# Layer two of a graph kernel with four sets of output banks, sums two blocks behind, and its eleventh row normalised by VectorE

### Which function is being tuned?

```python
edge_index = jnp.stack([src, dst])          # 100000 nodes, x is 100000 x 128 f32
h = jnp.maximum(_layernorm(x, axis=-1), 0.0)
x = x + _L0_gnn_ref(h, edge_index, ...)     # h @ W_self.T + b_self + mean over edges of (h[col] @ W_neigh.T + b_neigh)
h = jnp.maximum(_layernorm(x, axis=-1), 0.0)
x = x + _L1_gnn_ref(h, edge_index)          # relu(segment_sum(h[src] * dis[src] * dis[dst], dst)), dis = deg ** -0.5
return x
```

### Which lines change?

Layer two's ring goes from nine slots to eight, its sets of banks, `H`, `SEL` and `Y` from three to four, and a lot of staged indices from three blocks to four. The fourth set of banks is made of `p_O[1]` and `p_c`; TensorE writes both once before layer two starts, and ScalarE waits for that before it first writes them. VectorE's final sum, and the load and store that follow it, come two blocks behind TensorE in place of one. The eleventh row (the third gathered one) is normalised by VectorE in place of ScalarE, in two operations: multiply and add ahead of the statistics, and the maximum with zero behind them. TensorE and GpSimd wait for that row by a semaphore of its own. `H[1]` now holds three rows per set. Two semaphores of the setup are merged into one.

```diff
@@ -38,13 +38,13 @@
 HALF = 32
 XW = 132
 SLOTS = 64
-RING = (10, 9)
+RING = (10, 8)
 EARLY = 6
-HR = (2, 3)
+HR = (2, 4)
 HT = 5
 BANKS = 5
-LOT = (5, 3)
-LAG = (3, 1)
+LOT = (5, 4)
+LAG = (3, 2)
 MID = 7
 GATHER_AHEAD = 6
 STATS_AHEAD = 4
...
@@ -247,8 +247,9 @@
         factor = sb("factor", [P, max(RING), ROWS])
         shift = sb("shift", [P, max(RING), ROWS])
 
-        HW = [HR[l] * ROWS * D for l in range(2)]
-        H = [work[:, 0:HW[l]].rearrange("p (a b c) -> p a b c", a=HR[l], b=ROWS) for l in range(2)]
+        KEPT = (ROWS, DRAWS)
+        HW = [HR[l] * KEPT[l] * D for l in range(2)]
+        H = [work[:, 0:HW[l]].rearrange("p (a b c) -> p a b c", a=HR[l], b=KEPT[l]) for l in range(2)]
         SW = [HR[l] * PAIRS * P for l in range(2)]
         SEL = [work[:, HW[l]:HW[l] + SW[l]].rearrange("p (a b c) -> p a b c", a=HR[l], b=PAIRS) for l in range(2)]
 
...
@@ -317,8 +318,8 @@
 
             return p_O[(2 * off + g) % BANKS]
 
-        outs1 = ((p_O[0], p_O[2]), (p_O[3], p_O[4]), p_T)
         banks_dis = (p_O[1], p_c)
+        outs1 = ((p_O[0], p_O[2]), (p_O[3], p_O[4]), p_T, banks_dis)
 
         def found(b):
 
...
@@ -572,9 +572,8 @@
                 if not first(i, RING[l]):
                     pool.wait_ge(h_ready[l], 2 * (i - RING[l]) + 2)
                     pool.sem_inc(idx_seen[l], 1)
-                    if l == 0:
-                        pool.wait_ge(row_ready, i - RING[0] + 1)
-                        pool.sem_inc(idx_seen[0], 1)
+                    pool.wait_ge(row_ready[l], i - RING[l] + 1)
+                    pool.sem_inc(idx_seen[l], 1)
                 pool.wait_ge(idx_staged[l], turn * (RING[l] // LOT[l]) + off // LOT[l] + 1)
                 pool.sem_inc(idx_seen[l], 1)
 
...
@@ -726,13 +725,18 @@
                         act.wait_ge((aT_ps, agg_ready)[l], i - HR[l] + 1)
                         if l == 1:
                             act.wait_ge(y_ready[1], i - HR[1] + 1)
+                if l == 1 and first(i, HR[1]) and i == HR[1] - 1:
+                    act.wait_ge(s_disT, 2)
                 for r in rows:
-                    o = H[l][:, y, r, :]
-                    if l == 1 and r < BT:
+                    if l == 0:
+                        o = H[0][:, y, r, :]
+                    elif r >= BT:
+                        o = H[1][:, y, r - BT, :]
+                    else:
                         o = outs1[y][r % 2][:, P * (r // 2):P * (r // 2) + P]
                     last = nc.scalar.activation(o, row(l, s, r), ACT.Relu,
                                                 bias=shift[:, s, r:r + 1], scale=scale[:, s, r:r + 1])
-                    if r in (BT - 1, (ROWS - 2, ROWS1 - 1)[l]):
+                    if r in (BT - 1, (ROWS, ROWS1)[l] - 2):
                         last.then_inc(h_ready[l], 1)
 
             def spill_h(turn, off, g):
...
@@ -783,7 +787,7 @@
                 if there(1, turn, off + 2):
                     root(1, turn, off + 2)
                 if there(1, turn, off + 1):
-                    normalise(1, turn, off + 1, range(0, ROWS1))
+                    normalise(1, turn, off + 1, range(0, ROWS1 - 1))
 
             schedule(0, act, step0)
             act.wait_ge(s_disT, 1)
...
@@ -950,6 +954,7 @@
                 if not there(1, turn, off):
                     return
                 pe.wait_ge(h_ready[1], 2 * i + 2)
+                pe.wait_ge(row_ready[1], i + 1)
                 pe.wait_ge(sel_ready[1], i + 1)
 
                 for half in range(2):
...
@@ -960,13 +965,17 @@
                         for g in range(2):
                             q = slice(HALF * (2 * half + g), HALF * (2 * half + g) + HALF)
                             last = nc.tensor.matmul(outs1[p][g][:, P * col:P * col + P], SEL[1][q, p, part_of, :],
-                                                    H[1][q, p, BT + draw, :], start=False,
+                                                    H[1][q, p, draw, :], start=False,
                                                     stop=(half == 1 and part_of == 3), skip_group_check=True)
                 last.then_inc(agg_ready, 1)
 
             schedule(0, pe, step0)
 
             def fast():
+
+                pe.wait_ge(s_disl, 1)
+                nc.tensor.matmul(p_O[1][:, :], ones3[:, :], bias3[:, :], start=True, stop=True)
+                nc.tensor.matmul(p_c[:, :], ones3[:, :], bias3[:, :], start=True, stop=True).then_inc(s_disT, 1)
                 schedule(1, pe, step1)
 
             def general():
...
@@ -1393,6 +1402,22 @@
                 dve.wait_ge(aT_ps, i + 1)
                 V.reciprocal(rc[:, off % 2, :], p_c[:, 0:BT]).then_inc(counts_read, 1)
 
+            def scale_row(turn, off):
+
+                i, s, _ = place(1, turn, off)
+                r = ROWS1 - 1
+                dve.wait_ge(norm_ready[1], i + 1)
+                if not first(i, HR[1]):
+                    dve.wait_ge(agg_ready, i - HR[1] + 1)
+                V.tensor_scalar(H[1][:, off % HR[1], r - BT, :], row(1, s, r), scale[:, s, r:r + 1], shift[:, s, r:r + 1],
+                                ALU.mult, ALU.add).then_inc(row_scaled[1], 1)
+
+            def relu_row(turn, off):
+                i, _, _ = place(1, turn, off)
+                h = H[1][:, off % HR[1], DRAWS - 1, :]
+                dve.wait_ge(row_scaled[1], i + 1)
+                V.tensor_scalar(h, h, 0.0, None, ALU.max).then_inc(row_ready[1], 1)
+
             def finish1(turn, off, g):
 
                 i, s, _ = place(1, turn, off)
...
@@ -1442,20 +1467,24 @@
                         inverse(0, turn, i)
 
             def step1(turn, off):
+                if there(1, turn, off + 1):
+                    scale_row(turn, off + 1)
                 if there(1, turn, off + 3):
                     stats(1, turn, off + 3)
+                if there(1, turn, off + 1):
+                    relu_row(turn, off + 1)
                 if there(1, turn, off + 2):
                     inverse(1, turn, off + 2)
-                if there(1, turn, off - 1):
-                    finish1(turn, off - 1, 0)
+                if there(1, turn, off - 2):
+                    finish1(turn, off - 2, 0)
                 if there(1, turn, off + 2):
                     scales1(turn, off + 2)
                 if there(1, turn, off + SHIFT_AHEAD):
                     shifts(1, turn, off + SHIFT_AHEAD)
                 if there(1, turn, off + 1):
                     select(1, turn, off + 1)
-                if there(1, turn, off - 1):
-                    finish1(turn, off - 1, 1)
+                if there(1, turn, off - 2):
+                    finish1(turn, off - 2, 1)
 
             schedule(0, dve, step0)
 
```

More of the change, by code:

```diff
@@ L367, in gnn @@
         s_tab = sem("group_tables_ready")
-        s_pad = sem("table_end_cleared")
+        s_pad = sem("bias_rows_and_table_end_cleared")
         s_held = sem("links_held")
@@ L376, in gnn @@
         s_flag = sem("flag_ready")
-        s_blank = sem("bias_rows_blank")
         x_loaded = [sem(f"x_loaded{s}") for s in range(max(RING))]
@@ L389, in gnn @@
         norm_ready = [sem(f"norm_ready{l}") for l in range(2)]
-        row_scaled = sem("last_row_scaled")
-        row_ready = sem("last_row_ready")
+        row_scaled = [sem(f"last_row_scaled{l}") for l in range(2)]
+        row_ready = [sem(f"last_row_ready{l}") for l in range(2)]
         sel_ready = [sem(f"sel_ready{l}") for l in range(2)]
@@ L460, in _ @@
             sp.wait_ge(s_bpart, 3)
-            sp.wait_ge(s_blank, 1)
+            sp.wait_ge(s_pad, 1)
             for k in range(3):
@@ L553, in _ @@
                            allow_small_or_imprecise_dtypes=True).then_inc(s_const, 1)
-            pool.wait_ge(s_pad, 1)
+            pool.wait_ge(s_pad, 2)
             def stage(l, turn, off):
@@ L591, in last_row @@
                 nc.gpsimd.tensor_scalar(h, row(0, s, r), scale[:, s, r:r + 1], shift[:, s, r:r + 1],
-                                        ALU.mult, ALU.add).then_inc(row_scaled, 1)
-                pool.wait_ge(row_scaled, i + 1)
+                                        ALU.mult, ALU.add).then_inc(row_scaled[0], 1)
+                pool.wait_ge(row_scaled[0], i + 1)
                 pool.sem_inc(idx_seen[0], 1)
-                nc.gpsimd.tensor_scalar(h, h, 0.0, None, ALU.max).then_inc(row_ready, 1)
+                nc.gpsimd.tensor_scalar(h, h, 0.0, None, ALU.max).then_inc(row_ready[0], 1)
             def factors(turn, off):
@@ L862, in aggregate @@
                 pe.wait_ge(h_ready[0], 2 * i + 2)
-                pe.wait_ge(row_ready, i + 1)
+                pe.wait_ge(row_ready[0], i + 1)
                 pe.wait_ge(sel_ready[0], i + 1)
@@ L1041, in _ @@
             V.memset(eps[:, :], EPS)
-            V.memset(bias3[:, :], 0.0).then_inc(s_blank, 1)
+            V.memset(bias3[:, :], 0.0).then_inc(s_pad, 1)
             def point(n):
```

### What did one profiled run look like?

The page is one execution under the profiler, slowest core; times in us unless marked ns, Lnnn a source line. Parts: engine busy times, 40 slices in busy tenths (PEclk is TensorE's granted clock), DMA queues, the critical chain, the costliest instruction groups (busy, mean ns, idle before and its releaser), DMA issues.

```text
span 1184.7 us, 30272 instructions
## 1 busy us (share of the span) xinstructions
PE 1052.0 (89%) x9309; PEld 955.6 (81%) x9406; DVE 1056.4 (89%) x3040; ACT 1082.7 (91%) x2871; POOL 865.2 (73%) x1151
## 2 busy tenths in 40 slices
PE   1388999999999999999899993799999999999998
PEld 1377999999988989989799893678878888788786
DVE  7779989989989989989898863899999999999995
ACT  2378999999999999999899991999999999999997
POOL 4767777777777777777777723888888888888870
PEclk9689999999999999999999997555555555555555
DMA  6325766767666676667676626699999999999983
GB/s 208 120 69 162 211 197 206 221 189 215 191 212 189 195 212 190 215 190 212 171 215 187 197 110 237 180 299 294 283 288 290 276 291 287 284 288 285 286 279 126
DMA packets 82231, 259.39 MB, mean 219 GB/s; under 512 B 19986, under 2 KB 20356, under 8 KB 82116
## 3 DMA queue, kind: packets, MB, share of 16 engines
q1 hardware_dynamic: 58948, 210.86, 57.3%
q0 software_dynamic: 22400, 46.91, 13.9%
q10 hardware_dynamic: 768, 0.20, 0.1%
HBM read 152.93 MB, written 104.37 MB: 217 GB/s over the span
## 4 chain that ended last, share of the span: by engine, by line
ACT 40%; POOL 26%; issue 13%; PE 11%; DVE 7%; DMA 3%; POOLq 0%; ACTq 0%; DVEq 0%
POOL X L633 21%; ACT p_O L733 15%; ACT work L733 14%; ACT p_T L733 8%; PE p_O L904 3%; POOL work L591 3%; PE p_O L916 2%; POOL work L595 2%; PE p_T L879 2%; DMA X<-in_x,IDX 2%; PE p_T L854 2%; DVE ST L1323 1%; DVE area L1376 1%; ACT area L748 1%; DVE p_O L1366 1%
## 5 line engine op out<-in xcount | busy, mean ns | idle before, releaser
L733 ACT ACTIVATE work<-X,shift,scale 128x128 f32<-128x128 f32 x1372 | 564.7, 509 | 1.8 <-DVE shift L1357 1.8
L633 POOL DMA_INDIRECT X<-in_x,IDX x392 | 390.8, 997 | 129.7 <-issue 99.7
L1323 DVE BATCH_NORM_STATS2 ST<-X 128x6 f32<-128x256 f32 x1176 | 408.6, 416 | 31.6 <-DMA X<-in_x,IDX 29.5
L633 POOL DMA_INDIRECT X<-x_table,IDX x294 | 284.3, 967 | 76.4 <-issue 61.6
L962 PE MATMUL p_O<-work 32*128 32x128 f32 x2112 | 274.3, 437 | 42.8 <-DVE work L1340 25.2
L962 PEld LDWEIGHTS p_O<-work 32*128 32x128 f32 x2112 | 235.8, 323 | 81.2 <-ACT work L733 30.6
L904 PE MATMUL p_O<-wnT,area 128*128 128x128 f32 x1568 | 217.8, 283 | 1.0 <-DVE area L1376 1.0
L916 PEld LDWEIGHTS p_O<-wsT,area 128*128 128x128 f32 x1568 | 206.7, 192 | 7.3
L916 PE MATMUL p_O<-wsT,area 128*128 128x128 f32 x1568 | 207.1, 276 | 5.0
L733 ACT ACTIVATE p_O<-X,shift,scale 128x128 f32<-128x128 f32 x528 | 207.6, 454 | 0.7 <-DVE shift L1357 0.6
L904 PEld LDWEIGHTS p_O<-wnT,area 128*128 128x128 f32 x1568 | 192.8, 194 | 1.5 <-DVE area L1376 1.5
(11 more groups left out here) (165 smaller groups left out, 952.7 us busy)
## 6 DMA issues: line engine op xcount, KB each, us to landing
x_table<-area SPq DMA_DIRECT2D x98, 528.0 KB
X<-x_table SPq DMA_DIRECT2D x98, 528.0 KB
X<-in_x SPq DMA_DIRECT2D x98, 512.0 KB, 4.4
out_x<-area SPq DMA_DIRECT2D x98, 512.0 KB
X<-in_x,IDX POOLq DMA_INDIRECT x392
X<-x_table,IDX POOLq DMA_INDIRECT x294
moved<-held SPq DMA_DIRECT2D x32, 12.2 KB
es<-in_src SPq DMA_DIRECT2D x1, 488.5 KB, 3.6
```

What stands on the lines that cost most here:

```text
L633: nc.gpsimd.indirect_dma_start(got(s)[:, k, 0:w], None, table, bass.IndirectOffsetOnAxis(ap=IDX[:, s, k:k + 1], axis=0)).then_inc(gathered ...
L733: last = nc.scalar.activation(o, row(l, s, r), ACT.Relu, bias=shift[:, s, r:r + 1], scale=scale[:, s, r:r + 1])
L1323: last = V.bn_stats(ST[:, s, r:r + 2, :].rearrange("p r k -> p (r k)"), pair.rearrange("p r c -> p c r"))
```

### How fast was the old version?

| what | value |
|---|---|
| time, median of 3 | 1186.07 us (1183.56 to 1188.42) |
| the profiled execution's own time | 1186.59 us |
| its span in the trace | 1184.7 us |
| TensorE busy over the span | 1052.0 us, 89% |
| VectorE busy | 1056.4 us, 89% |
| ScalarE busy | 1082.7 us, 91% |
| GpSimd busy | 865.2 us, 73% |

### What did the forecast say?

ScalarE was taken to bound layer two at 4.43 us per block, then VectorE at 4.2 + 0.36 = 4.56 us; 0.13 us times 98 blocks adds 13 us, giving 1199 us, range 1187 to 1216 us.

### Did it help?

Run time went up by 1.1%.

The changed kernel takes 1197.09 us (median of 10, 1194.18 to 1198.77), the kernel before 1184.11 us in the same comparison (median of 10, 1179.2 to 1188.42). The ratio is 1.0108 with a 95% interval of [1.0091, 1.0125]: 13 us slower. The profiled execution took 1197.43 us, its span in the trace 1195.6 us.

The account below looks back on a forecast made before the run.

Parts of the forecast that it names:

- What set the pace before: Layer two before the change: ScalarE sets the pace, busy 49.98 of every 50 us, one block taking 4.43 us.
- What sets it after, and the main cause of the loss: Layer two after the change: VectorE becomes the pacemaker at 4.56 us per block; slower by over 0.5% given 0.70.
- What ScalarE would keep: ScalarE's block in layer two: giving up one of eleven rows saves 0.42 us and leaves it with 4.02 us.
- What VectorE needs without the row: VectorE's block in layer two: 4.2 us needed of 4.31 us busy, the rest being slack stretched out behind ScalarE.
- What the two operations cost: VectorE's two added operations of 128 elements per block: 0.15 to 0.22 us each, 0.36 us in the sum.
- The fourth set of banks, the later sums and the shorter ring: Layer two: banks and later sums loosen waits that cost almost nothing; one ring slot less is small, rather a cost.
- The sum: VectorE's block in layer two: 4.2 + 0.36 = 4.56 us; 0.13 us times 98 blocks is 13 us more.
- The strongest case against: Layer two: VectorE needs 4.1 us, operations 0.3 us, engines meet at 4.4 us, time stays 1184 us; within 0.5% given 0.22.

### Why was the prediction right?

**What set the pace before: ScalarE. Right.** It was busy 49.98 of 50 us in layer two, at 4.43 us per block, and with the row put back on it (all else as changed) it is busy 50.00 of 50 and the time is 1183.78 us, ratio to before 0.9995 [0.9982, 1.0008].

**What sets it after, and the main cause of the loss: VectorE's own work. Right.** VectorE, which had only about 0.2 us to spare per block, was given 0.37 us: the block went from 4.43 to 4.58 us, and VectorE is busy 49.61 of 50 us. The row moved alone, in the kernel before, takes 1196.67 us, ratio 1.0108 [1.0083, 1.0134], which is the ratio of the whole change, 1.0108 [1.0091, 1.0125]. And with 0.34 us of other work (one of six statistics) taken from VectorE in the changed kernel, the block falls by 0.35 us, from 4.58 to 4.23, and the time to 1164.13 us. ScalarE's saving of one row in eleven is real (45.26 of 50 us busy in place of 49.98), but it only turned into a wait for VectorE's final sum, 36.3 us between 770 and 1160 us.

The Trainium skill, in "Perfetto Trace Analysis", section "Identifying the Most-Contended Engine", has one find for VectorE, ScalarE and GpSimd the engine with the highest occupancy and work on that one. The traces agree, if it is read by stage: in layer two ScalarE leads with 49.98 before, VectorE with 49.61 after. Over the whole span VectorE and TensorE tie at 89% before and ScalarE has 91%, which hides how little VectorE has to spare.

**What ScalarE would keep: 4.02 us per block. Nearly right.** That took 0.42 us off for the row, a third of a record of three rows; from start to start a row is 0.38 us, and ScalarE's ten rows and root take 4.07 us. It made no difference, as VectorE was above both.

**What VectorE needs without the row: taken as 4.2 us. Right.** Its busy time before was 4.31 us per block, but part of that was stretched out behind ScalarE: records that follow each other without a wait overlap by some 0.08 us, and where VectorE waited that overlap was lost. In the changed kernel, where it waits for next to nothing, everything but the row takes 4.58 - 0.37 = 4.21 us. The direction had a reason, the size of 4.2 had no working behind it, so part of its closeness is luck.

**What the two operations cost: 0.15 to 0.22 us each, 0.36 us together. The sum was right, each of the two was not.** Multiply and add, with one scale and one shift per partition, delays its follower by 0.25 us (its record is 0.34 us long), the maximum with a constant by 0.12 us (0.20 us long); together 0.37 us. I had drawn one line through two other tensor_scalar operations of VectorE (629 ns for 784 elements, 195 ns for 64) and used it for both. That the errors cancel is luck; by estimate, two operations of the dearer kind would have been 0.50 us, and at 0.13 us per block times 98 the time some 13 us higher.

For these two the Trainium skill, in "VectorE: DVE Perf Modes", gives float32 tensor_scalar from SBUF to SBUF two elements per cycle (section "The perf-mode tier table"), and some 158 cycles on top at 0.96 GHz ("Side-by-side: where the cycles go for N=2048 bf16"). An estimate from that page is (64 + 158) / 0.96 = 231 ns for 128 elements. The trace's medians are 205 ns for the maximum, near it, and 336 ns for multiply and add, 0.1 us above it; the measurement decides.

**The fourth set of banks, the later sums and the shorter ring: said to be worth next to nothing. Right for the three together.** 1183.78 us with all of them and the row on ScalarE, against 1184.71 us without them. They loosen waits between TensorE and VectorE, and there were none to loosen: before the change the listed waits of TensorE were for ScalarE, 18.7 us in 400, and those of VectorE, 2.3 us, also for ScalarE.

**The sum.** 4.56 us per block was forecast and 4.58 measured; 13 us more and 1199 us forecast, 13 us more and 1197.09 us measured. The equal 13 us hide two small errors: a block lost 0.15 us and not 0.13, but the first ten of the 98 lost nothing. The 2 us between 1199 and 1197.09 lie in the kernel before, 1186.07 us in the three runs at hand then and 1184.11 us in the comparison. The strongest case against, that VectorE really needs 4.1 us and the operations 0.3, fell by 0.11 and 0.07 us.

### What carries over to other kernels?

When work is moved off the busiest engine, first read what the receiver has to spare in that stage, not over the whole span: here VectorE had 0.2 us per block and got 0.37, and the 0.15 us beyond the spare came back as time in each block. The new pace is the receiver's own work, added start to start (4.21 us plus the row), and not its busy time (4.31), which is stretched while it follows another. More buffers and a longer lag between stages paid nothing here, where the trace showed no wait that they could end.

### What was not expected?

- Two tensor_scalar operations of the same 128 float32 elements differ by a factor of two in what they cost a full VectorE: 0.25 us with a multiply and an add by per-partition values, 0.12 us with one maximum by a constant. Whether it is the two operands per partition, the second arithmetic operation or the different source tile wasn't separated.
- With VectorE's block cut to 4.23 us, VectorE (49.52 of 50 us) and TensorE (49.02) are both full, with TensorE's matmuls 4.21 us of the block: a gain beyond about 4.2 us per block would need work taken from both. ScalarE looks as full (48.99) and isn't: its work is about 4.07 us, and it still waits for VectorE's final sum (L1432, which ends at 1023.26). Its next row starts 0.39 us after its root, where the kernel before took 0.20:

```profile
1022.58 0.68 DVE L1432 SCALAR_TENSOR_TENSOR area<-p_c,X 128x512 f32<-128x512 f32 x1
...
1022.99 0.29 ACT L715 ACTIVATE sd<-ST,eps 128x11 f32<-128x11 f32 x1
...
1023.38 0.46 ACT L737 ACTIVATE p_O<-X,shift,scale 128x128 f32<-128x128 f32 x1
```

- TensorE's gap of 0.2 us between blocks, which looked like a fixed cost of its own, all but closed once ScalarE came earlier (matmuls of 4.21 us in a block of 4.23 us).
